# Biased attentions of a twelve-block decoder: scores, maximum and subtraction of a tile in two pairs of PSUM banks

## The diff under test

With a bias, a tile is handled in two parts, banks 0 and 1, then banks 2 and 3. TensorE writes bias and scores of a part, signals it, and goes to the next; each part waits only for the subtraction of the same part of the tile before. VectorE takes maximum and subtraction part by part. The exponential still takes the whole tile, after both. Without a bias the instructions are as before.

```diff
+            PARTS = 1 if bias is None else 2
+            banks_of = lambda part: range(4 // PARTS * part, 4 // PARTS * (part + 1))
...
                     def scores(t):
                         pe.wait_ge(s["masked"], t + 1)
-                        if t > 0:
-                            pe.wait_ge(s["subbed"], t)
-                        for g in range(4):
-                            add_bias(t, g)
-                        for b in range(PER):
-                            q = slice(b * SEQ, (b + 1) * SEQ)
-                            for g in range(4):
-                                rows = slice(32 * g, 32 * g + 32)
-                                mm = pe.matmul(PS[q, g, 0:256].rearrange("p (r k) -> p r k", r=4),
-                                               QT[rows, t * P + b * SEQ:t * P + (b + 1) * SEQ], KM[t][rows, :, q],
-                                               start=bias is None, stop=True)
-                        mm.then_inc(s["scored"], 1)
+                        for part in range(PARTS):
+                            if t > 0:
+                                pe.wait_ge(s["subbed"], PARTS * (t - 1) + part + 1)
+                            for g in banks_of(part):
+                                add_bias(t, g)
+                            for b in range(PER):
+                                q = slice(b * SEQ, (b + 1) * SEQ)
+                                for g in banks_of(part):
+                                    rows = slice(32 * g, 32 * g + 32)
+                                    mm = pe.matmul(PS[q, g, 0:256].rearrange("p (r k) -> p r k", r=4),
+                                                   QT[rows, t * P + b * SEQ:t * P + (b + 1) * SEQ], KM[t][rows, :, q],
+                                                   start=bias is None, stop=True)
+                            mm.then_inc(s["scored"], 1)
                         if t == 0:
                             busy(pe, 7, 8)
...
                     def shift(t):
-                        S = PS[:, 0:4, 0:256].rearrange("p g (r k) -> p g r k", r=4)
-                        dve.wait_ge(s["scored"], t + 1)
                         if t > 2:
                             dve.wait_ge(s["turned"], 2 * (t - 2))
-                        m = MX[t % 2].rearrange("p (g r) -> p g r", g=4)
-                        c.step(dve.tensor_reduce(m, S, AX.X, ALU.max))
-                        dve.tensor_tensor(four(EX[t % 3]), S, m.unsqueeze(3).broadcast_to([P, 4, 4, SEQ]), ALU.subtract)\
-                            .then_inc(s["subbed"], 1)
+                        for part in range(PARTS):
+                            n = 4 // PARTS
+                            gs = slice(n * part, n * part + n)
+                            S = PS[:, gs, 0:256].rearrange("p g (r k) -> p g r k", r=4)
+                            dve.wait_ge(s["scored"], PARTS * t + part + 1)
+                            m = MX[t % 2].rearrange("p (g r) -> p g r", g=4)[:, gs, :]
+                            c.step(dve.tensor_reduce(m, S, AX.X, ALU.max))
+                            dve.tensor_tensor(four(EX[t % 3])[:, gs], S, m.unsqueeze(3).broadcast_to([P, n, 4, SEQ]),
+                                              ALU.subtract).then_inc(s["subbed"], 1)
...
                     def exponent(t):
-                        act.wait_ge(s["subbed"], t + 1)
+                        act.wait_ge(s["subbed"], PARTS * (t + 1))
```

## What the kernel has to compute

```python
scores = jnp.einsum('bhqd,bhkd->bhqk', q, k) / math.sqrt(DK)
scores = scores + bias            # relative table, strict or causal mask, src bias, tgt bias
attn = jax.nn.softmax(scores, axis=-1)
out = jnp.einsum('bhqk,bhkd->bhqd', attn, v)
out = out.transpose(0, 2, 1, 3).reshape(b, s, E)
return out @ fc_w.T + fc_b
```

## Where the time went without the edit

| | before |
|---|---|
| median time of 3 | 1462.64 us |
| the profiled execution: time / span | 1462.17 us / 1460.2 us |
| mean granted TensorE clock | 0.919 |
| TensorE matmul busy | 1135.6 us (78%) |
| VectorE busy | 776.9 us (53%) |
| ScalarE busy | 548.9 us (38%) |
| maximum, L774: 64 times | 78.4 us, 1225 ns each |
| subtraction, L775: 64 times | 78.4 us, 1224 ns each |

### Profiler output for the unedited kernel

The page is one execution under the profiler, slowest core; times in us unless marked ns, Lnnn a source line. Parts: engine busy times, 40 slices in busy tenths (PEclk is TensorE's granted clock), DMA queues, the critical chain, the costliest instruction groups (busy, mean ns, idle before and its releaser), DMA issues. The chain is left out here.

```text
span 1460.2 us, 32576 instructions
## 1 busy us (share of the span) xinstructions
PE 1135.6 (78%) x13668; PEld 765.6 (52%) x13668; DVE 776.9 (53%) x2064; ACT 548.9 (38%) x960; POOL 301.6 (21%) x278
## 2 busy tenths in 40 slices
PE   3788899898897777785368867948898889978852
PEld 2456444365664444554254524926676767775621
DVE  5757333475664444366034774434556555564767
ACT  3445332244452222353233501325444444523540
POOL 0220000022020000020430204615444443420200
PEclk8899899999998999998689999969999999999985
DMA  5400576200000000003210034230000000000000
GB/s 206 139 2 3 137 195 184 68 1 2 2 2 1 2 1 2 1 2 122 69 56 1 2 98 128 64 110 2 2 2 2 2 2 2 2 2 1 2 0 15
DMA packets 31266, 59.80 MB, mean 41 GB/s; under 512 B 4456, under 2 KB 19432, under 8 KB 30768
## 3 DMA queue, kind: packets, MB, share of 16 engines
q1 hardware_dynamic: 25872, 46.52, 10.9%
q10 hardware_dynamic: 2688, 6.70, 1.2%
q0 software_dynamic: 2560, 4.49, 1.0%
HBM read 52.42 MB, written 9.77 MB: 43 GB/s over the span
## 5 line engine op out<-in xcount | busy, mean ns | idle before, releaser
L293 PE MATMUL PS<-identb,onesb 128*128 128x512 bf16 x467 | 134.8, 432 | 95.0 <-PEq L166 44.5
L680 POOL TENSOR_TENSOR BIG<-KT,CS 128x512 f32<-128x512 f32 x64 | 64.4, 1039 | 492.0 <-SPq L166 464.0
L293 PEld LDWEIGHTS PS<-identb,onesb 128*128 128x128 bf16 x467 | 46.4, 108 | 157.2 <-issue 92.7
L774 DVE TENSOR_REDUCE BIG<-PS 128x16 f32<-128x1024 f32 x64 | 78.4, 1225 | 67.0 <-PE PS L721 65.2
L820 ACT ACTIVATE BIG<-BIG 128x1024 f32<-128x1024 f32 x64 | 67.7, 1057 | 71.1 <-DVE BIG L775 71.1
L1531 DVE TENSOR_TENSOR BIG<-BIG 128x1024 f32<-128x1024 f32 x32 | 39.2, 1226 | 80.8 <-ACT BIG L1523 68.2
L747 PE MATMUL PS<-VD,BIG 128*64 128x18 f32 x2048 | 71.9, 212 | 12.0 <-ACT BIG L814 11.2
L775 DVE TENSOR_TENSOR BIG<-PS,BIG 128x1024 f32<-128x1024 f32 x64 | 78.4, 1224 | 2.2
L747 PEld LDWEIGHTS PS<-VD,BIG 128*64 128x64 f32 x2048 | 67.1, 138 | 23.0 <-issue 19.1
L814 ACT ACTIVATE BIG<-PS 128x512 f32<-128x512 f32 x128 | 69.6, 594 | 20.3 <-PE PS L734 18.9
L734 PE MATMUL PS<-CS,BIG 128*128 128x128 f32 x512 | 68.9, 278 | 0.9 <-ACT BIG L820 0.9
(11 more groups left out here) (443 smaller groups left out, 2419.8 us busy)
## 6 DMA issues: line engine op xcount, KB each, us to landing
BIG<-gates_dram SPq DMA_DIRECT2D x64, 256.0 KB, 4.3
BIG<-L2f_w_dram SPq DMA_DIRECT2D x48, 128.0 KB, 3.4
WT<-weights_dram ACTq DMA_DIRECT2D x1, 4685.5 KB
BIG<-L0f_w_dram SPq DMA_DIRECT2D x16, 256.0 KB, 3.3
BIG<-L1f_w_dram SPq DMA_DIRECT2D x16, 256.0 KB, 5.8
BIG<-L3a_w_dram SPq DMA_DIRECT2D x1, 2048.0 KB, 7.7
xs_dram<-slots_dram SPq DMA_DIRECT2D x1, 1300.0 KB, 12.1
EXTRA<-xs_dram SPq DMA_DIRECT2D x15, 81.2 KB, 2.1
```

The costliest lines, as they stand in the source:

```text
L293: pe.matmul(PS[:, bank, :].rearrange("p (r k) -> p r k", r=4), onesb[:, :], identb[:, :].unsqueeze(1).broadcast_to([P, 4, P]), start=True, ...
L680: pool.tensor_tensor(KM[t], KT[:, t * P:(t + 1) * P].unsqueeze(1).broadcast_to([P, GROUPS, P]), cst("gmask").unsqueeze(2).broadcast_to([P, ...
L774: c.step(dve.tensor_reduce(m, S, AX.X, ALU.max))
```

## Measured

New time over old: 1.0329, so slower.

The changed kernel takes 1511.97 us (median of 4 runs, 1503.86 to 1512.87) against 1462.57 us before (median of 4, 1459.06 to 1464.17). The ratio is 1.0329, 95% interval 1.0289 to 1.0369: slower by about 3.3%. The profiled execution took 1512.45 us, its span is 1510.6 us, and its mean granted TensorE clock 0.901 (0.919 before).

What follows compares the result with a forecast made beforehand. The prediction took TensorE to bound the biased attentions' tile loop. Added rounds of +21 us, less 6.5 us at first and last tiles and 1.5 us of waits, gave net +13 us: 1475 us, range 1461 to 1486.

Steps and rivals of the forecast that it cites:

- TensorE bounds the loop, and its wait on VectorE is worth at most 0.15 us a tile: Biased attentions' tile loop: TensorE sets the period; at most 0.15 us of a tile in L1's masked attention waits on VectorE.
- The direction, slower: Whole kernel: net +13 us, nearly 0.9%; slower by over 0.3% was given a chance of 0.73.
- A half round of scores takes 0.5 to 0.55 us: Scores in biased attentions: half rounds of 0.5 to 0.55 us against 0.72 whole, so two cost about 0.4 us more.
- two half rounds of a packed bias cost only 0.2 us more: Biases of L0's cross attention and both in L1's: split in halves, they lose some 0.2 us.
- together +0.6 us a tile in three attentions, +0.4 in two, +21 us in all: TensorE's added rounds in the five biased attentions: 24 tiles at +0.6 us and 16 at +0.4 give +21 us.
- The bias matmuls of the relative table, the source bias and the target bias are packed the same way: L0's cross attention and both in L1's: each bias taken as 32 packed instructions in 0.73 us.
- About 8 us come back at the ends and from the waits: Five biased attentions: 6.5 us back at first and last tiles, 1.5 us from waits in 14 tiles.
- The clock stays as it is: Granted TensorE clock: the prediction does not mention it and its sum has no term for it.
- The rival, that halves overlap in the array and the kernel gets faster (1455 us): Second half's bias runs under first half's scores, rounds cost nothing more, about 1455 us; faster by over 0.3%: 0.13.

## Afterwards

### Why the prediction was wrong

The main cause of the outcome: the change makes TensorE, which bounds these attentions, go through twice as many rounds of small matmuls of alternating shape, and a round costs nearly the same with half the instructions in it. In the attention with the relative bias, bias and scores of a tile grew from 1.31 us (two rounds) to 2.37 us (four rounds of 0.59). In the attention with the source bias the granted clock fell to 0.63 as well, and it went from 41.09 to 65.70 us. The kernel took 1511.97 us instead of 1462.57.

- *TensorE bounds the loop, and its wait on VectorE is worth at most 0.15 us a tile.* Right, for the tiles in the middle of an attention. With TensorE in halves and VectorE on whole tiles, bias and scores of a tile took the same 2.37 us and the kernel 1517.26 us, so the loss comes with TensorE's part of the change.
- *The direction, slower.* Right, and for the engine named.
- *A half round of scores takes 0.5 to 0.55 us, so two cost 0.4 us more than a whole one; two half rounds of a packed bias cost only 0.2 us more; together +0.6 us a tile in three attentions, +0.4 in two, +21 us in all.* This is the first step that failed, in its reason and in its size. Half rounds follow each other 0.59 us apart, whole ones 0.65 us, for scores and for a table's bias alike, so each of the two costs 0.53 us more: 2.37 - 1.31 = +1.06 us a tile with a table, 1.83 - 1.15 = +0.68 us with the full-width mask, some 36 us in all. The reason given was that only half as many instructions fit side by side. With the biases of all four banks written first and the scores still in two halves, the halves ran as one round of 0.72 us. The cost lies at the change between the bias's and the scores' shape, where with a table the weight loads stand still for 0.39 to 0.41 us each time. It is there even between the scores of one half and the source bias of the other, which share neither rows of the array nor banks. The Trainium skill's page "TensorEngine Tiling (Array Packing)", section Key Properties, says that a change of tiling mode drains the TensorE, while different tiles in one mode run in parallel; the trace agrees with both, by the 0.39 to 0.41 us at each change and by the halves that run as one round.
- *The bias matmuls of the relative table, the source bias and the target bias are packed the same way, 32 instructions in 0.73 us.* Wrong for the source bias. It has 8 instructions a tile, on 2 rows by 128 columns, in 0.71 us before. That is the attention in which the clock went.
- *About 8 us come back at the ends and from the waits, 1.6 us an attention.* Right in kind, and too small. Eight tiles at +1.06 us are 8.5 us, and the relative-bias attention grew by 6.2 us, so some 2.3 us came back in that one. Before, TensorE stood still for VectorE for 0.86 and 0.30 us ahead of its second and third tile, and both waits are gone. By the same sum the strict-mask attention got back 5.4 - 3.0 = 2.4 us.
- *The clock stays as it is.* This was assumed silently, and it is the largest miss. In the source-bias attention TensorE dropped to 1.2 GHz, for stretches in which its records show it busy all the time. With the target's table in its place the same halved attention took 46.28 us at a clock of 1.00, so about 65.7 - 46.3 = 19.4 us are the clock, or some 1 us less, as the source bias's four rounds took 2.45 us at full clock and a table's 2.37. With that attention in whole tiles again it took 41.43 us and the kernel 1481.83 us. The clock lost is not the same each time: with TensorE in halves and VectorE on whole tiles the attention took 58.28 us at 0.77. The Trainium skill's page "TensorE: Matmul & The Clock Gate", Part 1, says that the clock is set by how busy the array has recently been; in this trace the busy column could not have told it, as it read 5.00 of 5.00 us at a granted clock of 0.50. What told the cases apart was the kind of bias matmul and whether it stood between half rounds of scores. Without the clock's part the forecast still fails: with the target's table in place of the source bias the kernel took 1491.38 us, above the 1486 us at which the range ended.
- *The rival, that halves overlap in the array and the kernel gets faster (1455 us).* The halves do overlap when nothing of another shape stands between them, but in this change it does. Even without that cost, with all biases first, the kernel took 1483.5 us: TensorE then waits for both halves of VectorE's work, 0.3 us or more before seven of the eight tiles of the relative-bias attention, and two attentions ran at clocks of 0.91 and 0.92.

The sum as it came out in the profiled executions: rounds less what came back, 6.2 + 3.0 + 6.4 + 2.9 us in four attentions and about 5.2 us in the fifth (46.3 - 41.1, by its stand-in), together 23.7; the lost clock 19.4; and 7.4 us outside these attentions. Of the 7.4, 1.4 us lie right behind the source-bias attention, whose low clock lasts on into the next stage (12.39 us at 0.74 against 10.97 at 0.84). The other 6 us lie in two stretches without a changed instruction (190.87 us against 189.07, and 791.28 against 787.18), at granted clocks lower by 0.01 to 0.02. Why the clock was lower there stays open; executions of the kernel before also differ by up to 21 us among themselves, 1459.06 to 1480.32.

### What to carry to other kernels

Small matmuls that run side by side in the array should be counted in rounds, not in instructions: where two shapes alternate, splitting the work doubles the number of shape changes, and here each cost about 0.4 us, the length of one fp32 matmul with 256 columns. Before splitting a stage to let a second engine start earlier, read off how long the first engine waits for the second in a tile (here 0.15 us at most) and compare that with one more round (0.59 us). And check the granted clock of the stretch, as a stage whose bias matmuls use two rows of the array kept 0.96 of it in whole tiles and 0.63 in halves.

### What the runs showed of the hardware that was not expected

- A round of 16 matmuls on 32 rows by 64 columns takes 0.72 us, one of 8 takes 0.66, and one of 32 on 32 by 32 takes 0.73, one of 16 takes 0.66. The number of shape changes mattered far more than the number of instructions.
- A change of shape cost its 0.39 to 0.41 us behind fp32 matmuls that last 0.4 us each. Behind the bf16 mask matmuls (0.27 us each) the weight loads stood still for 0.21 us.
- A semaphore signal between two groups of such matmuls does not split the round: 16 of them took 0.72 us with a signal in the middle.
- TensorE ran at half its clock for stretches of 10 us and more with matmul records covering all of the time. The same attention held the full clock with 32-row bias matmuls, and 0.96 of it with the same two-row bias matmuls in one round before all the scores.
- Halving an operation of VectorE on 128x1024 fp32 from PSUM costs little: two of 0.69 us in place of one of 1.22.
- The clock also fell in part in halved attentions with one bias round a tile: 0.91 and 0.92 with the strict mask and the target's table, in the profiled execution of the kernel with all biases first.
